# Sums of the last stage in four PSUM banks by node tile, and adjacency reads between table writes

## The edit

On GpSimd each adjacency read is issued behind a table write instead of behind a table read. In the last stage four PSUM banks are set to zero first; edge tile t is added by TensorE onto bank (node tile modulo 4), whose place is read from a table into registers. VectorE takes up a node tile when `fin_ps` has reached the end of its edge tiles: it adds the bank to the residual, clears the bank (`bank_free`), and takes the statistics. Groups of 4, 4, 4 and 3 node tiles get their inverse root by a Newton iteration on VectorE, node tile 15 by ScalarE's root and a reciprocal; each tile is normalised in place and stored. ScalarE makes W for an edge tile only when the bank of its node tile is free. The values of the edges use PSUM banks 4 to 7 alone.

```diff
--- before.py
+++ after.py
@@ -108,7 +108,8 @@
         srt = sb("srt", [P, SP_, 3], I32)
         tend = sb("tend", [P, NT])[:, :]
         k_off = sb("k_off", [P, SP_], I32)
-        r_off = sb("r_off", [P, SP_], I32)
+        bank_off = sb("bank_off", [P, SP_], I32)
+        t_end = sb("t_end", [P, NT], I32)
         t_got = sb("t_got", [P, ET], I32)
         ef = sb("ef", [P, 8, ET])
         sub_f, obj_f, fn_f, ft_f, trash_f, ok_f, live, adj_got = (ef[:, k, :] for k in range(8))
@@ -355,12 +356,12 @@
         row_in = [sem(f"row_in{u}") for u in range(FREE_X1 // 2 + NT // 4)]
         fin_ps = sem("fin_ps")
         added = sem("added")
-        o_nb, o_norm, o_last = sem("o_nb"), sem("o_norm"), sem("o_last")
+        bank_free, o_norm = sem("bank_free"), sem("o_norm")
         out_dma = sem("out_dma")
 
         credits = ([(s, 2) for s in (hi_done, norm_done)]
                    + [(z1_sb, 4), (qk_sb, 2), (x1T_sb, 2),
-                      (P_free, NP_BUF)]
+                      (P_free, NP_BUF), (fin_ps, 1), (bank_free, 4 * KW)]
                    + [(s, 16) for s in qk_dma + x1_dma])
         CHUNKS = SP_ // CH
         FILL = (1, 1, 1, 1)
@@ -513,12 +514,10 @@
                     sp.wait_ge(ax_ps, 4 * NB)
                 sp.dma_start(xs[:, 4 * q:4 * q + 4, :], x1_view[:, 4 * q:4 * q + 4, :]).then_inc(x1_back, 16)
 
-            for i in (0, 1, 2, 3, 4, 9, 5, 10, 11, 6, 12, 7, 13, 14, 8, 15):
-                if i < 9:
-                    sp.wait_ge(o_norm, i + 1)
-                else:
-                    sp.wait_ge(o_last, i - 8)
-                sp.dma_start(a["out"][i * P:(i + 1) * P, :], xs[:, i, :]).then_inc(out_dma, 16)
+            for i in range(NT):
+                sp.wait_ge(o_norm, i + 1)
+                sp.dma_start(a["out"][i * P:(i + 1) * P, :].rearrange("p (a c) -> p a c", a=4), r_tile(r_place(i))
+                             ).then_inc(out_dma, 16)
             sp.wait_ge(out_dma, 16 * NT)
 
         @block.gpsimd
@@ -549,21 +548,21 @@
 
             pool.wait_ge(idx_ready, 1)
             pool.wait_ge(consts, 17)
+            adj_flat = a["adj"].rearrange("i (j o) -> (i j) o", o=1)
             for t in range(ET):
                 if t:
                     pool.wait_ge(t_out, 16 * t)
                 nc.gpsimd.indirect_dma_start(
                     out=t_dram, out_offset=bass.IndirectOffsetOnAxis(ap=tidx[:, t:t + 1], axis=0),
                     in_=eid[:, t:t + 1], in_offset=None).then_inc(t_out, 16)
+                nc.gpsimd.indirect_dma_start(
+                    out=adj_got[:, t:t + 1], out_offset=None, in_=adj_flat,
+                    in_offset=bass.IndirectOffsetOnAxis(ap=fn_i[:, t:t + 1], axis=0)).then_inc(aj_in, 16)
             pool.wait_ge(t_out, 16 * ET)
-            adj_flat = a["adj"].rearrange("i (j o) -> (i j) o", o=1)
             for t in range(ET):
                 nc.gpsimd.indirect_dma_start(
                     out=t_got[:, t:t + 1], out_offset=None, in_=t_dram,
                     in_offset=bass.IndirectOffsetOnAxis(ap=tidx[:, t:t + 1], axis=0)).then_inc(t_in, 16)
-                nc.gpsimd.indirect_dma_start(
-                    out=adj_got[:, t:t + 1], out_offset=None, in_=adj_flat,
-                    in_offset=bass.IndirectOffsetOnAxis(ap=fn_i[:, t:t + 1], axis=0)).then_inc(aj_in, 16)
 
             pool.wait_ge(sorted_init, 16)
             pool.wait_ge(sort_step, 3)
@@ -607,7 +606,7 @@
                 if FREE_X1 <= t < XR:
                     pool.wait_ge(added, t - FREE_X1 + 1)
                 if t >= XR:
-                    pool.wait_ge(fin_ps, t - XR + 1)
+                    pool.wait_ge(fin_ps, t - XR + 2)
                 nc.gpsimd.indirect_dma_start(
                     out=x_rows[t % XR], out_offset=None, in_=x1_dram,
                     in_offset=bass.IndirectOffsetOnAxis(ap=srt[:, t, 1:2], axis=0)).then_inc(row_in[landing(t % XR)[0]], 16)
@@ -931,28 +930,46 @@
             last.then_inc(stat_pe, 1)
 
             pe.wait_ge(ax_ev, 4 * NB)
+            zeros = zero[:, :].bitcast(BF16)
+            for b in range(4):
+                mm(ps[:, b, :], zeros[:, 0:P], zeros.unsqueeze(1).broadcast_to([P, 2, 2 * P]), start=True, stop=False,
+                   skip_group_check=True)
             pe.wait_ge(stat_dve, 4)
             for c in range(CHUNKS):
                 ks = ks_next
+                g = c // 2
+                if c % 2 == 0 and g >= 4:
+                    pe.wait_ge(v_ready, g - 3)
                 for k in range(min(CH, ST - c * CH)):
                     if k == 3 and c < CHUNKS - 1:
                         ks_next = node_tiles(c + 1)
                     t = c * CH + k
-                    g = t // 16
-                    last = mm(ps[:, g if g < 4 else g + 2, (t % 16) * KW:(t % 16) * KW + 27], ObT[:, t, :],
+                    last = mm(ps[:, 4 + g % 4, (t % 16) * KW:(t % 16) * KW + 27], ObT[:, t, :],
                               T27[:, ds(ks[k], 27)], start=(t % 16 == 0), stop=True, skip_group_check=True)
                 if c % 2:
                     last.then_inc(stat_pe, 1)
 
-            pe.wait_ge(v_ready, CHUNKS // 2)
-            for t in range(ST):
-                pe.wait_ge(W_ready, t + 1)
-                place, rows = landing(t % XR)
-                if place != landing((t - 1) % XR)[0]:
-                    pe.wait_ge(row_in[place], 16 * (rows * (t // XR) + min(rows, ST - t)))
-                if t >= 8:
-                    pe.wait_ge(added, NT + t - 7)
-                mm(ps[:, t % 8, :], W[t % WR], x_rows[t % XR], start=True, stop=True).then_inc(fin_ps, 1)
+            def node_banks(c):
+
+                _, vals = nc.values_load_multi_w_load_instructions(
+                    bank_off[0:1, c * CH:(c + 1) * CH], engines=[mybir.EngineType.PE], min_val=0, max_val=3 * BLK,
+                    skip_runtime_bounds_check_because="the table holds one of four banks")
+                return vals
+
+            banks = ps[:, :, :].rearrange("p b n -> p (b n)")
+            offs_next = node_banks(0)
+            for c in range(CHUNKS):
+                offs = offs_next
+                for k in range(min(CH, ST - c * CH)):
+                    if k == 3 and c < CHUNKS - 1:
+                        offs_next = node_banks(c + 1)
+                    t = c * CH + k
+                    pe.wait_ge(W_ready, t + 1)
+                    place, rows = landing(t % XR)
+                    if place != landing((t - 1) % XR)[0]:
+                        pe.wait_ge(row_in[place], 16 * (rows * (t // XR) + min(rows, ST - t)))
+                    mm(banks[:, ds(offs[k], BLK)], W[t % WR], x_rows[t % XR], start=False, stop=False,
+                       skip_group_check=True).then_inc(fin_ps, 1)
 
         @block.scalar
         def _(act):
@@ -1224,22 +1241,23 @@
             act.wait_ge(ax_ev, 4 * NB)
             for i in range(NT):
                 fn(r_tile(r_place(i)), r_tile(r_place(i)), ACT.Copy, scale=c_col[:, i:i + 1]).then_inc(r_scaled, 1)
-            for t in range(ST):
-                if t % 16 == 0:
-                    act.wait_ge(v_ready, t // 16 + 1)
-                if t >= WR:
-                    act.wait_ge(fin_ps, t - WR + 1)
-                fn(W[t % WR], Ob[:, t, :], ACT.Copy, scale=v_e[:, t:t + 1]).then_inc(W_ready, 1)
-
-            for g in range(2):
-                part = slice(8 * g, 8 * g + 8)
-                act.wait_ge(var_ready, NT + 8 * g + 8)
-                fn(rstd[:, part], var[:, part, 1], ACT.Sqrt, bias=cst[:, 0:1]).then_inc(dev_ready, 1)
-                act.wait_ge(rstd_ready, g + 3)
-                act.wait_ge(o_nb, g + 1)
-                for i in (range(0, 5), range(5, 9))[g]:
-                    fn(rows4(xs[:, i, :]), r_tile(r_place(i)), ACT.Identity, scale=rstd[:, i:i + 1],
-                       bias=n_col[:, i:i + 1]).then_inc(o_norm, 1)
+            act.wait_ge(sort_step, 4)
+            for c in range(CHUNKS):
+                _, tiles_of = nc.values_load_multi_w_load_instructions(
+                    k_off[0:1, c * CH:(c + 1) * CH], engines=[mybir.EngineType.Activation], min_val=0, max_val=KW * (NT - 1),
+                    skip_runtime_bounds_check_because="the table is clamped to the last node tile")
+                if c % 2 == 0:
+                    act.wait_ge(v_ready, c // 2 + 1)
+                for k in range(min(CH, ST - c * CH)):
+                    t = c * CH + k
+                    act.wait_ge(bank_free, (tiles_of[k] & (KW * NT - 1)) + KW)
+                    if t >= WR:
+                        act.wait_ge(fin_ps, t - WR + 2)
+                    fn(W[t % WR], Ob[:, t, :], ACT.Copy, scale=v_e[:, t:t + 1]).then_inc(W_ready, 1)
+
+            fn(dterm[:, 32:33], cst[:, 0:1], ACT.Sqrt)
+            act.wait_ge(var_ready, 2 * NT)
+            fn(rstd[:, NT - 1:NT], var[:, NT - 1:NT, 1], ACT.Sqrt, bias=cst[:, 0:1]).then_inc(dev_ready, 1)
 
         @block.vector
         def _(dve):
@@ -1577,8 +1595,9 @@
```

(96 more changed lines are left out.)

## The computation

```python
_w = (1.0 + jnp.arange(2048, dtype=jnp.float32)) ** (-0.5)
_w = _w / _w.mean()
_pij = jnp.clip(0.0078125 * _w[:, None] * _w[None, :], 0.0, 1.0)
adj = (uniform(2048, 2048) < _pij) | eye(2048)            # float32
pairs = randint(key, (10000, 2), 0, 1500)                 # sub, obj

x = _layernorm(x + gat_and_mlp(x, adj, ...), axis=-1)     # first layer

# second layer
q = (x[sub] @ Wq.T + bq).reshape(-1, HEADS, DK)
k = (x[obj] @ Wk.T + bk).reshape(-1, HEADS, DK)
att = ((q * k).sum(-1) / np.sqrt(DK)).T
scores = zeros((HEADS, n, n)).at[:, sub, obj].set(att)    # a later pair overwrites an earlier equal one
scores = where(adj == 0, -inf, scores)                    # mask = (1 - adj).astype(bool)
scores = scores.at[:, di, di].set(1e-07)
attn = softmax(scores, axis=2)
x = _layernorm(x + (attn.sum(axis=0) / HEADS) @ x, axis=-1)
```

## Where the time went without the edit

| | |
|---|---|
| median of 3 runs | 1170.95 us (1170.93 to 1173.93) |
| profiled execution | 1171.2 us, span 1169.5 us |
| TensorE matmul busy | 1074.7 us (92%) |
| VectorE busy | 849.5 us (73%) |
| GpSimd busy | 628.2 us (54%) |
| ScalarE busy | 323.5 us (28%) |

### Its profile

The page is one execution under the profiler, slowest core; times in us unless marked ns, Lnnn a source line. Parts: engine busy times, 40 slices in busy tenths (PEclk is TensorE's granted clock), DMA queues, the critical chain, the costliest instruction groups (busy, mean ns, idle before and its releaser), DMA issues.

```text
span 1169.5 us, 13201 instructions
## 1 busy us (share of the span) xinstructions
PE 1074.7 (92%) x3679; PEld 504.5 (43%) x3679; DVE 849.5 (73%) x1473; ACT 323.5 (28%) x513; POOL 628.2 (54%) x581
## 2 busy tenths in 40 slices
PE   6998999999999999999878899987999998968990
PEld 3554454444444444444333344433444443544440
DVE  3844898999999999999375655556877775157776
ACT  1366552120121002000148333331111112043442
POOL 1012233443478888878627774026777777057750
PEclk9998999999999999999989999998999999968995
DMA  8655322111110111110220133236888887457753
GB/s 250 261 195 182 131 92 63 28 29 32 32 28 28 28 28 28 32 38 22 82 71 3 37 109 114 108 121 185 265 272 265 269 263 216 144 175 206 213 163 144
DMA packets 73932, 144.72 MB, mean 124 GB/s; under 512 B 27054, under 2 KB 28283, under 8 KB 71323
## 3 DMA queue, kind: packets, MB, share of 16 engines
q1 hardware_dynamic: 43898, 79.98, 20.4%
q0 software_dynamic: 29408, 63.08, 18.6%
q10 hardware_dynamic: 576, 1.05, 0.3%
HBM read 126.73 MB, written 17.33 MB: 123 GB/s over the span
## 4 chain that ended last, share of the span: by engine, by line
POOL 28%; PE 28%; DMA 24%; issue 11%; DVE 8%; SPq 1%; ACT 1%; DVEq 0%; ACTq 0%; POOLq 0%
DMA t_dram<-eid,tidx 21%; PE ps L807 9%; POOL t_got L561 9%; POOL ef L564 9%; PE ps L955 7%; POOL arena L586 6%; PE ps L830 4%; POOL arena L593 4%; DVE junk L1286 2%; PE ps L790 2%; PE ps L758 1%; PE ps L942 1%; DMA arena<-k_dram,srt 1%; DVE stats L1681 1%; PE ps L782 1%
## 5 line engine op out<-in xcount | busy, mean ns | idle before, releaser
L750 PE MATMUL ps<-arena 128*128 128x512 f32 x768 | 329.8, 592 | 0.0
L1401 DVE SCALAR_TENSOR_TENSOR arena<-arena,q_col,adjT 128x512 f32<-128x512 f32 x384 | 279.4, 749 | 26.3 <-PE ps L750 3.2
L750 PEld LDWEIGHTS ps<-arena 128*128 128x128 f32 x768 | 145.9, 190 | 183.7 <-issue 117.8
L555 POOL DMA_INDIRECT t_dram<-eid,tidx x80 | 92.4, 1155 | 227.2 <-DMA t_dram<-eid,tidx 167.6
L830 PE MATMUL ps<-U,adjT 128*128 128x512 bf16 x512 | 155.7, 386 | 4.2 <-ACT adjT L1197 4.2
L586 POOL DMA_INDIRECT arena<-k_dram,srt x94 | 95.2, 1012 | 88.4 <-DMA k_dram<-arena 60.1
L735 PE MATMUL ps<-arena 128*128 128x512 f32 x256 | 115.0, 603 | 3.2 <-DVE arena L1386 3.2
L561 POOL DMA_INDIRECT t_got<-t_dram,tidx x80 | 104.0, 1301 | 25.5 <-issue 24.1
L564 POOL DMA_INDIRECT ef<-in_adj,fn_i x80 | 101.7, 1271 | 25.3 <-issue 25.3
L571 POOL DMA_INDIRECT s_dram<-pay,addr x80 | 87.4, 1092 | 50.7 <-DVE addr L1455 26.7
L807 PE MATMUL ps<-WT,arena 128*128 128x512 f32 x256 | 112.6, 593 | 1.6 <-ACT arena L1144 1.6
(11 more groups left out here) (293 smaller groups left out, 1292.3 us busy)
## 6 DMA issues: line engine op xcount, KB each, us to landing
arena<-in_adj SPq DMA_DIRECT2D x16, 1024.0 KB, 4.9
arena<-q_dram SPq DMA_DIRECT2D x43, 256.0 KB, 3.8
arena<-r_dram SPq DMA_DIRECT2D x30, 256.0 KB, 3.3
adjT<-f_dram SPq DMA_DIRECT2D x4, 1280.0 KB, 10.4
den<-rden_dram SPq DMA_DIRECT2D x32, 128.0 KB, 3.0
U<-in_x SPq DMA_DIRECT2D x2, 2048.0 KB, 9.3
x_dram<-arena SPq DMA_DIRECT2D x16, 256.0 KB, 2.1
q_dram<-arena SPq DMA_DIRECT2D x16, 256.0 KB, 2.0
```

Source lines behind the costliest of these rows:

```text
L555: nc.gpsimd.indirect_dma_start(out=t_dram, out_offset=bass.IndirectOffsetOnAxis(ap=tidx[:, t:t + 1], axis=0), in_=eid[:, t:t + 1], in_offs ...
L750: mm(ps[:, 2 * v + u, :], Us[u][:, j, :], Pw[j % NP_BUF], start=(j == 0), stop=(j == NT - 1)).then_inc(P_free, 1)
L1401: v.scalar_tensor_tensor(out=Pw[j % NP_BUF], in0=r_b[u], scalar=q_col[:, j, ds(hp * 2 + u, 1)], in1=adjT[:, j, ds(b * BLK, BLK)], op0=ALU.max,
```

## Timing with the edit

The kernel needs nearly the same time, 0.33% less.

The changed kernel takes 1167.18 us (median of 20 runs, 1163.45 to 1170.43); the kernel before, run beside it, 1170.94 us. The ratio is 0.9967, 95% interval 0.9952 to 0.9982: faster by a third of a per cent, with an interval that leaves out 1. The profiled execution takes 1165.77 us with a span of 1164.0 us. The time of the kernel before differs more from one execution to the next than one table of three runs shows; in later sessions it lay between 1159 and 1176 us, apart from one slow execution of 1177 us, and this bears on what the change is worth.

What follows compares the result with a forecast made beforehand. The prediction took the sort to wait for the last adjacency read, and TensorE in the last stage for VectorE's clearing of bank 3. 1171 - 12 - 23 + 28 = 1164, plus 4 us: 1168 us, range 1154 to 1180.

Steps and rivals of the forecast that it cites:

- stall: Last stage, before edge tile 12: TensorE waits 26 us, from 12 to 38 us, until VectorE has cleared bank 3.
- slow matmuls: Last stage, after TensorE's wait for bank 3: the next matmuls run slower, costing about 2 us.
- register loads: Queues of TensorE and ScalarE: loading registers was claimed to add 4 us.
- the front: Sort after attention: no more waiting for the last adjacency read; 10.2 us of idle and about 1.8 of matmul time go, -12 us.
- the end: After the last matmul: about 30 us shrink to about 7, as only node tile 15 is left; -23 us.
- the input fills only the first twelve edge tiles: Last stage: some 110 of 10,000 edges live; node tiles 0 to 11 get one edge tile each, node tile 15 gets 12 to 93.
- The reads hidden in the waits for landings: GpSimd: 80 table writes cost 320 us, 168 of them waiting; a 1.3 us read issue fits into each wait.

## Looking back

### Why the prediction was right

The forecast was 1168 us, a little faster, from -12 us in front of the sort, -23 us behind the last matmul, +28 us for a stall and slow matmuls inside the last stage, and 4 us for register loads. Measured were 1167.18 us and a ratio of 0.9967 (0.9952 to 0.9982). The mechanism was right in both halves. That the total came within 1 us is in part luck: two terms were off, and the front's gain was taken from one trace.

The two traces, before and changed, give -12.0 us in front of the last stage, +25.2 us for the stall in it, +2.8 us for the slow matmuls and -21.5 us at the end: -5.5 us, from 1171.2 to 1165.7 us, and the traced execution of the changed kernel took 1165.77 us.

**The main cause.** The net gain is small because one half of the change loses what the other wins. The reads moved alone give 1162 us, ratio 0.996 (0.9927 to 0.9994); the banks alone give 1175.5 us, ratio 1.0079 (1.0045 to 1.0113). By the medians these are about -8 and +5 us, near the measured -3.8 of both together; the ratios do not multiply to 0.9967, as the kernel before beside them had far more short executions (see the front below). The banks lose because TensorE is held back at the head of the stage: it reaches edge tile 12 after 38.3 us, where it reached it after 13.1 us before (1058.6 to 1071.7), since that tile's bank is cleared only after VectorE has added and cleared twelve node tiles, taken the statistics of eleven and normalised eight. With the same work in another order on VectorE, adds and clearings first, edge tile 12 starts after 19.4 us and the kernel takes 1146.5 us.

**That the input fills only the first twelve edge tiles: right.** The forecast gave each of the first twelve node tiles one edge tile and all others to node tile 15, and this decided the sign of the stage. The trace agrees: VectorE takes node tiles 0 to 11 while TensorE runs the first 24 matmuls, two for each edge tile, it takes 12 to 14 without waiting for a matmul, and then one wait of 58.66 us comes before node tile 15, while the rest of the 82 edge tiles run. With some seven edge tiles to each node tile, TensorE would need an estimated 6 us for one (0.87 us each) and VectorE 2.17 to 3.4, so the banks would by this reckoning come free in time; that input was not tried.

**The stall, forecast 26 us: right, 25.2 measured.** The chain to the clearing of bank 3 was forecast at 38 us and took 37.7, and edge tile 12 followed after 38.3. Errors cancel in it: a node tile was forecast at 2.4 us and took 2.17, a group's root and normalisation 5.1 against 4.8, about 3 us too much together, while the 2.3 us from TensorE's first matmul to VectorE's first add were left out. The start of edge tile 12 in the kernel before was put at 12 us and was 13.1. Moving just the two group ends out of the chain took away 9.7 us, twice 4.8.

**The slow matmuls behind it, forecast 2 us: 2.8 measured.** From edge tile 12 to the last matmul's end TensorE took 70.5 us before and 73.3 after. The first 4 matmuls behind the stall took 3.78 us, where the same 4 took 1.88 before; once the clock is up, 32 of this shape run in 13.90 us. In the 38.3 us before it the engine ran 24 matmuls, busy for 19 us, at a mean granted clock of 0.63, between the two levels of 1.2 and 2.4 GHz. The Trainium skill, in "TensorE: Matmul & The Clock Gate", "What's actually happening", says that the throttled state is the default and that activity releases it; the trace agrees.

**The end, forecast -23 us: right in kind, -21.5 measured.** It was forecast as about 30 us that shrink to 7. Before, 27.3 us lay between the last matmul and the end of the span; after, 5.8 us: an add of 0.69, statistics of 0.69 and 0.18, a root of 0.29, a normalisation of 0.55 and one store.

**The register loads, forecast 4 us: wrong, none was seen.** TensorE now reads a bank address for each edge tile from a register, and ScalarE a count to wait for. In the steady part 32 matmuls take 13.90 us as before. That the matmuls of 0.43 us leave room for the loads is a reading, not tested. With this term at zero the sum would have been 1164 us, 1.8 us below the traced execution and 3 below the median. So these 4 us, which no run shows, made up for the end and for a traced execution shorter than the median: this is the luck in the total.

**The front, forecast -12 us: right for the pair of traces, too large on average.** The forecast held that the sort waits for the last adjacency read, and that the reads issued between the table writes end long before. The mechanism holds, but the step took one trace's wait of 10.25 us of TensorE, and 1.8 us of slow matmuls behind it, for a constant of the kernel. Two other executions with the reads in their old place had 8.6 and 1.2 us. By the medians of two comparisons the moved reads were worth 8.4 and 7.6 us, by the ratios less (0.997, with an interval from 0.993 to 1.001, and 0.996).

In these three executions (waits of 10.25, 8.6 and 1.2 us) GpSimd issued the last read at 579.1, 574.5 and 573.0 us, around the moment at which the sort is otherwise free to start (572 us), and the sort's first step came 5.1, 7.2 and 2.4 us after that issue. SyncE issues a load of 2 MB at 575.3, 574.5 and 575.4 us. So the two reads that took long were issued with it or behind it, and the quick one 2.4 us before it. That the load delays a read issued late is what the three traces suggest; no run moved it. The changed kernel issues its last table read at 477.8 us, so nothing of this is left.

Because the kernel before varies so much, the measured ratio belongs to its session. There the kernel before stayed below 1165 us in 2 of 20 executions, and averaged 1170.7; in the two later sessions in 11 of 25 and 10 of 23, and averaged 1167.2 (the one of 1177 us left out) and 1167.6. The changed kernel averaged 1166.9. Whether the wait accounts for all executions of the kernel before near 1160 us was not settled: none of them was traced. The wait is not all that varies: two traces of the kernel with only the reads moved, both without a wait in the sort, begin the last stage at 1047.7 and 1052.2 us, and of this difference 2.9 us lie in 24 matmuls behind a wait of 3.79 us (10.65 us at a granted clock of 1.00, 13.55 us where it was 0.66).

**The reads hidden in the waits for landings: right, with one wrong number.** The forecast said that an adjacency read fits into each write's wait for its landing, and that 80 writes cost 320 us; 59.6 us of that were GpSimd's wait before the first write. The page of the changed kernel has the groups (busy, mean ns of one, then the idle time before them):

```profile
L555 POOL DMA_INDIRECT t_dram<-eid,tidx x80 | 97.5, 1219 | 126.8 <-DVE tidx L1313 58.9
...
L563 POOL DMA_INDIRECT t_got<-t_dram,tidx x80 | 106.2, 1327 | 24.4 <-issue 24.1
...
L558 POOL DMA_INDIRECT ef<-in_adj,fn_i x80 | 95.3, 1192 | 25.5 <-issue 25.5
```

The loop of writes (L555; L558 are the adjacency reads in it) went from 261 us to 286 us although it now holds the 80 adjacency reads, and the reads of the table behind it (L563) need 130 us instead of 255 for both kinds. A write's wait for its landing fell from 168 us over 79 writes to 53.5 us over 32. A landing takes 2.1 us at the least and 2.6 in the median (2.5 before). The Trainium skill, in "DMA: Bandwidth & Descriptors", "Anatomy of one DMA — SWDGE (gpsimd) path", gives a fixed cost of about 2.0 us, most of it the receipt of the write; the shortest landings here agree. A chain of writes that each wait for the one before leaves a hole, 2.1 us on average here (168 us over 79), and one independent issue of 1.2 us fits into it.

### What to carry to other kernels

When a buffer that the bottleneck engine needs back is freed by an engine with several duties, put the freeing first and everything that only the output needs last: this order alone was worth 20 us of 1167 here (1146.5 us by 4 executions), more than the whole change. Before finer-grained overlap is costed, look at how the data fills the pieces; here 12 of 94 edge tiles carry all the edges, so the first 12 are a short burst that runs at VectorE's pace, and the 82 behind them all wait for one bank. And a wait that one trace shows where two chains end close together is a draw, not a constant: compare several executions before it goes into a sum.

### What was not expected of the hardware

A fresh bank address for TensorE and a fresh value for ScalarE to wait for, loaded into registers for each step, cost TensorE nothing that the trace shows beside matmuls of 0.43 us (32 in 13.90 us with and without). In the neighbouring stage with matmuls of 128x27, most rows of 8 take 1.08 to 1.09 us and are followed by 0.57 us of idle, in the kernel before too; the program loads eight fresh addresses for each such row. That the loads are this idle time, and that longer matmuls hide them, fits both stages, but no run took the loads away. VectorE's small dependent steps on 128x4 elements take 0.16 us each and follow one another every 0.20 us; the fifteen of one inverse root cost 3.0 us, more than the normalisation of four tiles of 512 columns that they serve (1.92 us).
